# Gated cross-attention and feed-forward block: q and k kept in SBUF, scores as 32-row tiles, one written-out order

## The edit

q and k no longer leave the chip: ScalarE writes them from PSUM into fp32 tiles, q once for even and once for odd heads with the other heads' rows set to zero, so that 32 rows hold two heads. Each score phase of one sequence fills four PSUM banks, one for each strip of 32 rows; the mask (first phase) and the negated maximum (second) come in by matmuls of their own. The maxima go through a transpose on TensorE and a product on VectorE instead of DRAM. bank_x goes away, and the projections, the feed-forward part and the transposes share the two banks of bank_f and one of bank_t. The loop is written out: a plan gives each step a nominal time, sorted once, and every engine takes its steps in that order; a sequence's first scores, the second scores of the one before, the mix of the one two before and the output of the one three before stand in one slot, with pieces of the feed-forward part of two groups before between them. The square moves from GpSimd to VectorE (read from PSUM), its low half from VectorE to GpSimd, and the copy of the mix from VectorE to ScalarE. The core of the diff:

```diff
+FILL = (
+    ((("LowRank", -2, 0), ("Up", -2, 0)), (("Up", -2, 1), ("Up", -2, 2), ("Up", -2, 3), ("Up", -2, 4))),
+    ((("XTurn", 1, 0), ("Up", -2, 5), ("XTurn", 1, 1)), (("Up", -2, 6), ("Up", -2, 7), ("V", 0, 1), ("Down", -2, 0))),
+    ((("Q", 1, 0), ("Down", -2, 1)), (("Down", -2, 2), ("Down", -2, 3))),
+    ((("Turn3", -1, 0), ("Q", 1, 1), ("Turn3", -1, 1)), (("K", 1, 0), ("K", 1, 1), ("V", 1, 0))),
+)
...
+        if n < SEQS:
+            put(t, "S1", n)
+            t += UNIT_PIECES["S1"]
+            put(t + 0.2, "Max", n)
+            put(t + 2.7, "MaxSplit", n)
+        if 0 <= n - 2 < SEQS:
+            for half in range(2):
+                put(t, "Mix", n - 2, half)
+                t += UNIT_PIECES["Mix"]
+            put(t + 0.2, "MixOut", n - 2)
+        t = turn2(t)
+        t = fill(t, 0, ())
+        if n < SEQS:
+            t = max(t, start + 4.2)
+        if 0 <= n - 1 < SEQS:
...
-        bank_score = psum("bank_score", [P, 2, 512])
+        bank_score = psum("bank_score", [P, STRIPS, 512])
...
-        bank_x = psum("bank_x", [P, 512])
-        bank_t = psum("bank_t", [P, 2, 512])
+        bank_t = psum("bank_t", [P, 512])
...
+        q_tile = sb("q_tile", [P, 2, DC, SG, 2, SEQ], F32)
+        k_tile = sb("k_tile", [P, 2, DC, TOK], F32)
...
-        q_stack = sb("q_stack", [P, HEADS, TOK], BF16)
-        k_stack = sb("k_stack", [P, HEADS, TOK], BF16)
...
-        scratch_qk = nc.dram_tensor("scratch_qk", (2, 3, D, TOK), BF16, kind="Internal").ap()
...
+        def free_f_bank(pe, *step):
+            n = F_ORDER.index(step)
+            if n >= 2:
+                pe.wait_ge(*emptied(F_ORDER[n - 2]))
+
+        def free_t_bank(pe, *step):
+            n = T_ORDER.index(step)
+            if n >= 1:
+                pe.wait_ge(*emptied(T_ORDER[n - 1]))
...
-            def x_stack(g, half):
-
-                cols = slice(half * TOK // 2, (half + 1) * TOK // 2)
-                need(sp, s2_done, STEPS * (g - 1) + (half + 1) * STEPS // 2)
-                row = scratch_mask[bass.ds(g, 1), cols]
-                sp.dma_start(k_stack[ROW_MASK:ROW_MASK + 1, :, cols],
-                             row.unsqueeze(1).to_broadcast([1, HEADS, TOK // 2])).then_inc(k_stacked[half], 16)
-                for which, names, tile, done in ((0, Q_PARTS, q_stack, q_stacked), (1, K_PARTS, k_stack, k_stacked)):
-                    if half == 0:
-                        for c in range(DC):
-                            sp.wait_ge(parts_written[DC * which + c], 16 * (g + 1))
-                    for n, part in enumerate(names):
-                        sp.dma_start(tile[DEPTH * n:DEPTH * (n + 1), :, cols],
-                                     scratch_qk[which, part, :, cols].rearrange("(h d) t -> d h t", d=DEPTH)
-                                     ).then_inc(done[half], 16)
...
+            def max_scores(n):
...
+                need(pe, exp_done, 2 * (n - 1))
+                for j in range(STRIPS):
+                    rows = slice(STRIP * j, STRIP * (j + 1))
+                    pe.matmul(bank_score[:, j, :].rearrange("p (h k) -> p h k", h=4),
+                              seq_pick[rows, n:n + 1].to_broadcast([STRIP, P]),
+                              mask_rows[rows, :].unsqueeze(1).to_broadcast([STRIP, 4, SEQ]), start=True, stop=False)
+                for c in range(DC):
+                    for e in range(2):
+                        for j in range(STRIPS):
+                            rows = slice(STRIP * j, STRIP * (j + 1))
+                            mm = pe.matmul(bank_score[:, j, (2 * c + e) * SEQ:(2 * c + e + 1) * SEQ],
+                                           q_tile[rows, g % 2, c, b, e, :], k_tile[rows, g % 2, c, toks],
+                                           start=False, stop=c == DC - 1 and e == 1)
+                mm.then_inc(s1_done, 1)
+
...
-                for n in range(4):
-                    h = 4 * quarter + n
-                    mm = pe.matmul(bank_score[:, s % 2, n * SEQ:(n + 1) * SEQ], q_stack[0:ROWS_S1, h, toks],
-                                   k_stack[0:ROWS_S1, h, toks], start=True, stop=True)
-                mm.then_inc(s1_done, 1)
...
+            def exp_scores(n):
+                g, b = n // SG, n % SG
+                pe.wait_ge(shift_made, n + 1)
+
+                pe.wait_ge(max_taken, min(n + 2, SEQS))
+                if n == 0:
+                    pe.wait_ge(ones_made, ONES)
+                for j in range(STRIPS):
+                    rows = slice(STRIP * j, STRIP * (j + 1))
+                    pe.matmul(bank_score[:, j, :], ones_r[rows, :], shift_rows[rows, :, :].rearrange("p h q -> p (h q)"),
+                              start=True, stop=False)
+                for c in range(DC):
+                    for j in range(STRIPS):
+                        rows = slice(STRIP * j, STRIP * (j + 1))
+                        mm = pe.matmul(bank_score[:, j, 2 * c * SEQ:2 * (c + 1) * SEQ], k_tile[rows, g % 2, c, toks],
+                                       q_tile[rows, g % 2, c, b, :, :].rearrange("p e q -> p (e q)"),
+                                       start=False, stop=c == DC - 1)
+                mm.then_inc(s2_done, 1)
+
...
+            def q_out(g, c, e):
+                act.wait_ge(q_projected, DC * g + c + 1)
+                need(act, s2_done, SG * (g - 1))
+                if g == 0 and c == 0 and e == 0:
+                    act.wait_ge(bias_q_made, 1)
+                act.activation(q_tile[:, g % 2, c, :, e, :], f_bank("Q", g, c).rearrange("p (b q) -> p b q", b=SG),
+                               ACT.Identity, bias=bias_q[:, c, e:e + 1], scale=even_odd[:, e:e + 1]).then_inc(q_made, 1)
...
+            def k_out(g, c):
+                act.wait_ge(k_projected, DC * g + c + 1)
+                need(act, s2_done, SG * (g - 1))
+                act.activation(k_tile[:, g % 2, c, :], f_bank("K", g, c), ACT.Identity, bias=bias_qk[:, 1, c:c + 1]
+                               ).then_inc(k_made, 1)
...
+            def exp_scores(n, half):
+                act.wait_ge(s2_done, n + 1)
+                need(act, mix_done, 2 * (n - 1) + half + 1)
+                if n == 0 and half == 0:
+                    act.wait_ge(mask_made, 2)
+                act.activation(probs[:, 2 * half:2 * half + 2, :, :].rearrange("p j h q -> p (j h q)"),
+                               bank_score[:, 2 * half:2 * half + 2, :].rearrange("p j s -> p (j s)"), ACT.Exp,
+                               bias=mask_cols[:, n:n + 1], scale=float(DEPTH) ** -0.5).then_inc(exp_done, 1)
...
+            def split_max(n):
+                dve.wait_ge(max_taken, n + 1)
+                need(dve, max_turned, n)
+                dve.tensor_scalar(max_parts[:, :, 0:4], maxima[:, :, :], -1.0, None, ALU.mult).then_inc(max_high, 1)
+                dve.wait_ge(max_high, n + 1)
+                dve.scalar_tensor_tensor(max_parts[:, :, 4:8], maxima[:, :, :], -1.0, max_parts[:, :, 0:4].bitcast(F32),
+                                         ALU.mult, ALU.subtract).then_inc(max_split, 1)
+
+            def shift(n):
+                dve.wait_ge(max_turned, n + 1)
+                need(dve, s2_done, n)
+                dve.tensor_tensor(shift_rows[:, :, :], bank_t[:, 0:P].unsqueeze(1).to_broadcast([P, 4, SEQ]),
+                                  head_pick[:, :].unsqueeze(2).to_broadcast([P, 4, SEQ]), ALU.mult).then_inc(shift_made, 1)
...
+            def square_up(g, u):
+                dve.wait_ge(relu_made, HC * g + u + 1)
+                need(dve, sq_lo_made, HC * g + u - 1)
+                dve.scalar_tensor_tensor(square[:, u % 2, :], f_bank("Up", g, u), fc_scale[:, u:u + 1], relu[:, u % 2, :],
+                                         ALU.mult, ALU.mult).then_inc(square_made, 1)
...
+            def sq_low(g, u):
+                pool.wait_ge(square_made, HC * g + u + 1)
+                pool.wait_ge(sq_hi_made, HC * g + u + 1)
+                pool.tensor_tensor(sq_lo[:, u, :], square[:, u % 2, :], sq_hi[:, u, :].bitcast(F32), ALU.subtract
+                                   ).then_inc(sq_lo_made, 1)
```

More of the change, by code:

```diff
@@ L65 @@
 MASKED = 1e30
[L67 to L156, removed]
-    steps = []
[L159 to L167, removed]
@@ L170, in stages_before @@
[L170 to L180, removed]
@@ L183, in stages_after @@
[L183 to L189, removed]
@@ L192, in walk @@
[L192 to L205, removed]
+UNIT_PIECES = {"S1": 1.2, "S2": 1.2, "Mix": 0.75, "Turn4": 0.5, "Turn2": 0.25, "Out": 0.7, "MaxTurn": 0.15,
+               "XTurn": 0.5, "Q": 1.4, "K": 1.4, "V": 1.4, "Turn3": 0.5, "LowRank": 1.0, "Up": 1.2, "Down": 1.9,
+               "SumRow": 1.0, "SumCol": 6.0}
@@ L208, in need, with users, walk @@
+PLAN = plan()
+def users(names):
+    return [step[1:] for step in PLAN if step[1] in names]
+F_ORDER, T_ORDER = users(F_JOBS), users(T_JOBS)
+F_BANK = {step: n % 2 for n, step in enumerate(F_ORDER)}
+def walk(stages):
+    for _, name, *arg in PLAN:
+        if name in stages:
```

(87 more changed lines are left out.)

782 lines of the change are left out of this document (410 added, 372 removed).

## The program it belongs to

```python
q = split_heads(layernorm(x) @ Wq + bq); k = split_heads(ctx @ Wk + bk); v = split_heads(ctx @ Wv + bv)
logits = where(key_mask, einsum('bhqd,bhkd->bhqk', q, k) / sqrt(16), -inf)
attn = einsum('bhqk,bhkd->bhqd', softmax(logits), v)
x = x + tanh(g_xattn) * (attn @ Wo + bo)
n = layernorm(x)
h = n @ ternary(w_fc).T + gate * (n @ v.T @ fast_b.T @ u.T)
r = maximum(h, 0)
x = x + tanh(g_ffn) * ((r * r) @ ternary(w_proj).T)
```

## Baseline

| | before |
|---|---|
| median of 3 runs | 601.08 us |
| the three runs | 599.5, 601.08, 601.63 us |
| span of the profiled execution, first to last instruction | 602.8 us |
| instructions | 11,490 |
| TensorE (PE) busy | 483.8 us, 80% |
| weight loads (PEld) busy | 363.3 us, 60% |
| VectorE (DVE) busy | 398.1 us, 66% |
| GpSimd (POOL) busy | 261.0 us, 43% |
| ScalarE (ACT) busy | 256.9 us, 43% |
| bytes moved by DMA | 59.79 MB |
| mean granted TensorE clock | 0.878 of full speed |

### Its profile

The page is one execution under the profiler, slowest core; times in us unless marked ns, Lnnn a source line. Parts: engine busy times, 40 slices in busy tenths (PEclk is TensorE's granted clock), DMA queues, the critical chain, the costliest instruction groups (busy, mean ns, idle before and its releaser), DMA issues.

```text
span 602.8 us, 11490 instructions
## 1 busy us (share of the span) xinstructions
PE 483.8 (80%) x3900; PEld 363.3 (60%) x3900; DVE 398.1 (66%) x796; ACT 256.9 (43%) x432; POOL 261.0 (43%) x247
## 2 busy tenths in 40 slices
PE   0681687779996899789996999689968997599595
PEld 0371565566685567656774677466856676467475
DVE  6268657788766776857767776786677757465542
ACT  1441134236622583148523762367316831284260
POOL 7344145327910583137603781169114831053143
PEclk9995577879997799969996999789986999599888
DMA  7429927982599429951897169933991199400101
GB/s 243 159 95 129 158 95 116 95 136 86 97 96 110 134 75 112 108 166 54 107 99 166 60 110 98 132 105 94 100 122 65 57 124 99 88 6 2 36 0 36
DMA packets 85900, 59.79 MB, mean 99 GB/s; under 512 B 5584, under 2 KB 83440, under 8 KB 85872
## 3 DMA queue, kind: packets, MB, share of 16 engines
q1 hardware_dynamic: 85872, 59.43, 59.5%
HBM read 42.23 MB, written 17.18 MB: 99 GB/s over the span
## 4 chain that ended last, share of the span: by engine, by line
PE 27%; issue 20%; DMA 15%; POOL 13%; DVE 12%; SPq 11%; ACT 3%; POOLq 0%; DVEq 0%; ACTq 0%
DMA out_x<-kept 11%; SPq L475 10%; POOL square L1102 6%; PE bank_x L519 4%; PE bank_mix L640 4%; DMA k_stack<-scratch_qk 4%; PE bank_f L717 3%; PE bank_f L718 3%; POOL rest L1075 3%; POOL parts L1079 3%; PE bank_score L625 3%; PE bank_t L519 2%; DVE sq_lo L1024 2%; PE bank_f L519 2%; PE bank_t L651 2%
## 5 line engine op out<-in xcount | busy, mean ns | idle before, releaser
L787 ACT ACTIVATE probs<-bank_score 128x512 f32<-128x512 f32 x128 | 74.7, 592 | 76.7 <-PE bank_score L625 76.3
L948 DVE TENSOR_REDUCE maxima<-bank_score 128x4 f32<-128x512 f32 x128 | 86.5, 684 | 31.2 <-PE bank_score L597 29.6
L1102 POOL TENSOR_TENSOR square<-relu 128x512 f32<-128x512 f32 x64 | 72.7, 1139 | 40.3 <-ACT relu L821 38.2
L597 PE MATMUL bank_score<-k_stack,q_stack 97*128 97x128 bf16 x512 | 58.4, 251 | 34.0 <-DMA k_stack<-scratch_qk 21.7
L1024 DVE TENSOR_TENSOR sq_lo<-square,sq_hi 128x512 fp32r<-128x512 f32 x64 | 66.1, 1037 | 24.1 <-POOL square L1102 23.4
L717 PE MATMUL bank_f<-pj_tern,sq_hi 128*128 128x256 f32 x256 | 68.7, 300 | 4.4 <-DVE sq_lo L1024 4.1
L597 PEld LDWEIGHTS bank_score<-k_stack,q_stack 97*128 97x128 bf16 x512 | 37.5, 113 | 56.3 <-issue 32.8
L1107 POOL TENSOR_TENSOR kept<-y,kept 128x256 f32<-128x256 f32 x32 | 23.4, 731 | 101.3 <-DVE y L1032 101.2
L1075 POOL TENSOR_TENSOR rest<-qk,parts 128x512 f32<-128x512 f32 x32 | 44.4, 1388 | 46.2 <-DVE parts L933 46.2
L718 PE MATMUL bank_f<-pj_tern,sq_lo 128*128 128x256 f32 x256 | 64.3, 283 | 0.0
L640 PE MATMUL bank_mix<-probs,vals 128*32 128x128 f32 x1024 | 53.8, 288 | 1.9 <-DVE mix_t L971 1.9
(11 more groups left out here) (131 smaller groups left out, 955.8 us busy)
## 6 DMA issues: line engine op xcount, KB each, us to landing
scratch_qk<-parts SPq DMA_DIRECT2D x32, 384.0 KB, 2.5
q_stack<-scratch_qk SPq DMA_DIRECT2D x96, 128.0 KB, 5.3
k_stack<-scratch_qk SPq DMA_DIRECT2D x96, 128.0 KB, 9.3
x_in<-in_x SPq DMA_DIRECT2D x8, 512.0 KB, 4.2
c_in<-in_ctx_t SPq DMA_DIRECT2D x8, 512.0 KB, 3.6
x_and_norm<-in_x SPq DMA_DIRECT2D x8, 512.0 KB, 3.4
out_x<-kept SPq DMA_DIRECT2D x8, 512.0 KB, 10.8
fc_in<-in_w_fc_t SPq DMA_DIRECT2D x1, 1024.0 KB, 7.9
```

Of the source, the lines that this page charges most:

```text
L597: mm = pe.matmul(bank_score[:, s % 2, n * SEQ:(n + 1) * SEQ], q_stack[0:ROWS_S1, h, toks], k_stack[0:ROWS_S1, h, toks], start=True, stop=True)
L787: act.activation(probs[:, s % PROB_BUFFERS, :, :].rearrange("p n t -> p (n t)"), bank_score[:, s % 2, :], ACT.Exp, scale=float(DEPTH) ** - ...
L948: dve.tensor_reduce(maxima[:, b, 4 * quarter:4 * quarter + 4], bank_score[:, s % 2, :].rearrange("p (n k) -> p n k", n=4), AX_X, ALU.max). ...
L1102: pool.tensor_tensor(square[:, u % 2, :], relu[:, u % 2, :], relu[:, u % 2, :], ALU.mult).then_inc(square_made, 1)
```

## A guess before measuring

TensorE was taken to bound the kernel: 484 us busy + 16 more + 25 start + 10 end is 535, and a better clock brings it to 525 us, between 478 and 575 eight times in ten; faster 0.86.

## Timing with the edit

The kernel now needs 11.3% less time.

The kernel after takes 532.53 us (median of 4 runs, 529.42 to 534.52) against 601.36 us for the kernel before beside it: ratio 0.8875, 95% interval 0.8836 to 0.8915. The profiled execution took 534.52 us, its span is 532.7 us, 70.1 us shorter than the 602.8 of before.

The account below looks back on a forecast made before the run.

Parts of the forecast that it names:

- the longer maxima have three sequences to hide behind: VectorE's maxima (86.5 us) become four times longer pieces, but with three sequences to hide behind.
- What the change takes away is mostly idle time of TensorE, at the start.: TensorE, idle 35.6 us in the first 62 us and 17.0 in the next 68, mainly loses idle time there.
- The score phases cost 54 + 54 us and 18 for mask and shift.: TensorE's two fp32 score phases, now 58.4 + 51.7 us, priced like the mix (53.8 us), plus mask and shift products.
- 484 busy + 16 more + 25 start + 10 end is 535.: Whole kernel: TensorE's busy time, added score work, idle time left at start and end, in us, before the clock's gain.
- The terms for start and end: TensorE idle time: about 25 us left of the first stretch, some 10 at the end where feed-forward work runs alone.
- few us per group: TensorE idle time expected to remain in each group outside the start and end; named without an exact size.
- the busy term: TensorE's busy time in the sum: 484 us plus 16 more for the scores.
- A slightly better granted clock.: A denser TensorE gets a clock slightly above the steady stretch's 0.87, taking the sum from 535 to 525 us.
- The other side: Slower case: row tiles pass two at a time, score phases cost 216 + 18 us, total near 645; slower given 0.11.

## Review

### Why the prediction was right, and where it was not

The forecast was 525 us (478 to 575) and faster; measured were 532.5 us, a ratio of 0.8875 (0.8836 to 0.8915). That the time came so close was luck: two errors of opposite sign met. TensorE's busy time was forecast at 490 us (500, less 10 for a better clock) and was 442.6; its idle time was forecast at 35 us and was 90.1.

**The cause of the gain.** The profiles put the 70 us of span into three main pieces. TensorE is idle 29 us less (119.0 to 90.1). It is busy 41.2 us less, and most of that is its clock: 105.3 us of its busy time ran at the lower level before and 38.6 after. With a stall put into the kernel after, a score phase took 1.95 us at the lower clock and 1.06 at the full one; at that ratio the 66.7 us that left the lower level are worth about 30, an estimate. Projections, transposes, preparation, up and output products, whose matmuls are the same in number, fell by as much together (279.3 to 249.5 us, with nothing counted twice). About 12 us are the mix, whose passes now come in runs of 32 and no longer of 8 (46.8 to 34.3 us, counted the same way). In steady work it is the clock above all: TensorE is idle as long per group of four sequences as it was (7.5 us before, 7.2 after), and yet a group takes 58.0 us instead of 64.9, as its busy time fell from 57.4 to 50.8 us.

Which part of the change brought this was priced by runs for some 39 of the 69 us:

- The loads of the q and k stacks cost the kernel before 26 us: with them left out from the second group on it took 574.7 us instead of 600.9, a group took 60.7 us and the mean clock rose from 0.88 to 0.93. Most of that seems to go through the store of the group before, which stood behind those loads and landed after 10.8 us: with two buffers for the rows that wait for that store, and the loop written out, the kernel took 582.8 us, 17 to 18 less. Writing out the loop was not timed alone.
- The place of the preparation of the feed-forward weights costs about 13 us: with all of it put ahead of the first maximum in the kernel after, that took 545.9 us. The kernel before has only a part of it there, so 13 is an upper bound for this piece.
- The other 30 or so lie in the rest of the new order and were not isolated by a run. Here belongs the mix: its row stayed at 53.3 us when only the stacks' loads were left out, though the clock rose, and stands at 36.6 in the kernel after. That longer runs are the reason is read from the timelines, not shown by a run.

Two parts of the change are conditions of the gain rather than sources of it. With the four 32-row strips issued one after the other the kernel after took 657.6 us, slower than the kernel before. With one slot less depth it took about 581 us, since TensorE then waits for each sequence's own maximum; so the forecast held that the longer maxima have three sequences to hide behind (in the kernel after TensorE's waits for maxima add up to 8.2 us). The pieces do not add up exactly, as each was timed in one order of work.

**"What the change takes away is mostly idle time of TensorE, at the start."** This step failed. Idle time fell by 29 us in all, by 14 in the first 130 us, and busy time by 41. The reason given, that q and k are split, stored and stacked by DMA before the first score, was half of it. The first scores did wait 11.3 us for the stack, until 60.7 us. But with no stack loaded at all they started at 51.0 us and the first maximum still came at 63.7 (61.8 before, 32.4 after), because VectorE had other work first: preparation of the feed-forward weights and the next group's normalising. The order of the work sets the start as much as the loads do: with the preparation put first, the kernel after has its first maximum at 69.1 us without any stack. What the splitting into parts costs was not tested.

**"The score phases cost 54 + 54 us and 18 for mask and shift."** The right mechanism at the wrong price: four 32-row tiles do run side by side, and by their rows the phases cost 37.0 + 36.9, with 30.9 for mask and shift, 104.8 instead of 126. The price was read off the row of the mix before, 53.8 us, which held the start and end of 128 short runs; in long runs the same passes cost 36.6. Rows also count shared time twice, so such prices do not add up to busy time: with nothing counted twice the phases took 87.0 us before and 88.7 after, 2 us more where the sum had 16. The Trainium skill's page "TensorEngine Tiling (Array Packing)", section "Key Properties", says that tiles load weights and multiply in parallel, and this trace agrees: the row of the first phase's passes stood at 118.3 us strip by strip and at 37.0 side by side.

**"484 busy + 16 more + 25 start + 10 end is 535."** The terms for start and end were good where they were set: 23.6 us idle in the first 62, and 11 from 480 us on. The sum left out the next 68 us, with 15.2 idle, and the "few us per group" that the text had named: between 130 and 480 us TensorE was still idle 40.4 us of 350. That omission, 56 us, hid the error in the busy term.

**"A slightly better granted clock."** Undersized: the sum took 10 us for it, and it was worth about 30. Between 200 and 270 us the clock went from 0.87 to 0.98, from 340 to 480 us to 1.00. Before, TensorE was short of work for some 15 us at each group's border (2.5 to 3.2 us busy in windows of 5), fell to 0.50, and was at 0.50 in a window in which it was busy all 5 us. A stall of 5.6 us put into the kernel after, by sending k through DRAM, lowered the clock to 0.64 in that window and 0.67 in the next, and the score phase behind it took 1.95 us instead of 1.06; seven such stalls, 38 us of waiting, cost 52 us (one run). The Trainium skill's page "TensorE: Matmul & The Clock Gate", section "HAM oscillation", describes the same: waits for data between short stretches of work send the clock back, and each stretch starts slow. The trace agrees, with the numbers above.

**The other side.** Strips that do not overlap were named as the strongest way to a slower kernel, near 645 us for two at a time. Issued strip by strip, in a run made for it, they gave 657.6 us. The condition was the right one; in the kernel as it stands the strips do overlap.

### What to carry to other kernels

Look for who stands behind a transfer in the queue: the loads seem to have cost more through a store that they delayed and a copy that waited for it (17 to 18 of 26 us, with the loop written out) than through the matmuls that read them. When a price is read from a row, look at how long the runs were that it was measured in, and at what the row shares with its neighbours; eight passes in 0.42 us and 32 in 1.08 us are the same instructions. When two engines are late at the same place, taking out one wait moves little: the first scores came 9.7 us earlier and the first maximum did not. And compare idle time and busy time apart: a steady group here lost 7 us without losing any idle time, because its work no longer ran at the lower clock.

### What the runs showed of the hardware that was not expected

- What four 32-row strips side by side save depends on what they pass. Against strips one after the other, counted from each start to the next where the clock was full: 2.7 times for fp32 passes of 128 columns (83.9 to 31.1 ns each), 1.7 for 256 columns (101.0 to 60.7 ns), 2.5 for bf16 pieces of 512 columns (138.5 to 56.5 ns). The runs of one strip were short, 8 or 4 passes, which is part of the difference.
- The same busy time in 5 us did not always lower the clock. In the kernel after TensorE was busy 2.74 us of the 5 from 195 us on and the next window shows 0.66; it was busy 2.74 us of the 5 from 255 us on too, and the next window shows 1.00.
